# VectorE's scan without a loop, a split end, and C coefficients by transpose and copy, in a gated state-space block

**Profile.** The page is one execution under the profiler, slowest core; times in us unless marked ns, Lnnn a source line. Parts: engine busy times, 40 slices in busy tenths (PEclk is TensorE's granted clock), DMA queues, the critical chain, the costliest instruction groups (busy, mean ns, idle before and its releaser), DMA issues.

```text
span 696.2 us, 17194 instructions
## 1 busy us (share of the span) xinstructions
PE 642.3 (92%) x4465; PEld 424.0 (61%) x4465; DVE 655.2 (94%) x2113; ACT 542.7 (78%) x1345; POOL 119.3 (17%) x229
## 2 busy tenths in 40 slices
PE   8799999999999999999999999999999999987965
PEld 6667666666665666666566666656666665643532
DVE  5557999999999999999999999999999999999993
ACT  4577888987878798787879878787988878887550
POOL 0112133111111121111112111111211111132100
PEclk9989999999999999999999999999999999999795
DMA  5489986767787666778867677786667778667500
GB/s 142 138 215 231 232 211 172 208 169 185 188 211 198 176 183 173 181 188 211 205 169 185 172 180 191 208 207 175 182 167 183 193 203 218 166 163 179 144 8 8
DMA packets 75051, 123.93 MB, mean 178 GB/s; under 512 B 8544, under 2 KB 21112, under 8 KB 75016
## 3 DMA queue, kind: packets, MB, share of 16 engines
q1 hardware_dynamic: 75024, 123.62, 69.0%
HBM read 110.97 MB, written 12.58 MB: 177 GB/s over the span
## 4 chain that ended last, share of the span: by engine, by line
DVE 66%; issue 22%; PE 2%; ACT 2%; DVEq 0%; POOL 0%; ACTq 0%; POOLq 0%
DVE pre L571 43%; DVE h L579 22%; DVE yg L587 1%; PE pv L458 1%; ACT xv L759 1%; PE py L425 0%; PE pv L455 0%; ACT zx L730 0%; ACT xnT L711 0%; PE pv L445 0%; PE pv L380 0%; ACT xh L704 0%; DVEq L651 0%; ACT ygT L771 0%; PE pv L363 0%
## 5 line engine op out<-in xcount | busy, mean ns | idle before, releaser
L571 DVE SCALAR_TENSOR_TENSOR pre<-h,ad,xv 128x256 f32<-128x256 f32 x768 | 338.1, 480 | 11.1 <-ACT xv L759 10.9
L759 ACT ACTIVATE xv<-xv,bc 128x512 f32<-128x512 f32 x384 | 272.9, 747 | 0.0
L579 DVE TENSOR_SCALAR h<-pre 128x256 f32<-128x256 f32 x1024 | 254.7, 290 | 0.1
L425 PE MATMUL py<-h,cw 128*32 128x512 f32 x1024 | 138.2, 612 | 23.7 <-DVE h L579 23.6
L347 PEld LDWEIGHTS pc<-diag,xr 128*128 128x128 f32 x1024 | 122.6, 193 | 26.7 <-issue 25.1
L347 PE MATMUL pc<-diag,xr 128*128 128x128 f32 x1024 | 134.1, 280 | 1.4 <-ACT xr L670 1.2
L571 DVE SCALAR_TENSOR_TENSOR pre<-h,ad,pv 128x256 f32<-128x256 f32 x256 | 110.8, 473 | 5.7 <-issue 3.2
L730 ACT ACTIVATE zx<-pv,cols 128x48 f32<-128x48 f32 x248 | 52.5, 364 | 62.8 <-PE pv L380 62.8
L923 POOL TENSOR_SCALAR ad<-th,acol 128x16 f32<-128x16 f32 x32 | 18.6, 581 | 348.0 <-ACT th L741 338.7
L336 PEld LDWEIGHTS pg<-xt,win 128*128 128x128 f32 x512 | 59.7, 191 | 23.2 <-issue 22.5
L336 PE MATMUL pg<-xt,win 128*128 128x128 f32 x512 | 65.3, 281 | 0.5 <-ACT sg L765 0.5
(11 more groups left out here) (81 smaller groups left out, 658.0 us busy)
## 6 DMA issues: line engine op xcount, KB each, us to landing
xv<-xn_scratch SPq DMA_DIRECT2D x384, 256.0 KB, 4.8
xn_scratch<-xn SPq DMA_DIRECT2D x32, 256.0 KB, 2.1
xt<-in_xT SPq DMA_DIRECT2D x32, 128.0 KB, 2.1
xtb<-in_xT SPq DMA_DIRECT2D x32, 128.0 KB, 2.1
out<-fin SPq DMA_DIRECT2D x32, 128.0 KB, 1.7
win<-in_w_in SPq DMA_DIRECT2D x2, 512.0 KB, 5.1
wout<-in_w_out SPq DMA_DIRECT2D x1, 512.0 KB, 6.5
rows<-in_rows SPq DMA_DIRECT2D x1, 100.0 KB
```

Source lines behind the costliest of these rows:

```text
L425: mm = pe.matmul(py[k % 2][32 * q:32 * q + 32, :], c_of[:, 128 * r + 32 * q:128 * r + 32 * q + 32], h[:, (4 * r + q) % 8, :], start=False, ...
L571: dve.scalar_tensor_tensor(out=pre[:, half], in0=h[:, (s - 1) % 8, half], scalar=ad[k % 2][:, s:s + 1], in1=v[:, half], op0=ALU.mult, op1= ...
L579: dve.tensor_scalar(h[:, s % 8, half], pre[:, half], -CLIP, CLIP, ALU.max, ALU.min).then_inc(s_h[e], 1)
L759: act.activation(xv[j][:, n, :], xv[j][:, n, :], ACT.Copy, scale=bc[j][:, 0, s:s + 1]).then_inc(s_v, 1)
```

**Old kernel.**

| what | before |
|---|---|
| time, median of 3 runs | 697.72 us |
| profiled execution: its time / its span | 698.05 us / 696.2 us |
| VectorE busy | 655.2 us (94%) |
| TensorE matmul busy | 642.3 us (92%) |
| ScalarE busy | 542.7 us (78%) |
| GpSimd busy | 119.3 us (17%) |
| VectorE idle, waiting for ScalarE's xv (all of it before 70 us) | 10.9 us in 7 times |
| granted TensorE clock, 137 to 600 us / 655 to 680 us / 680 to 696.2 us | 1.00 / 0.90 / 0.52 |

**Task.**

```python
xr, gate = jnp.split(x @ W_in.T, 2, axis=-1)            # x (8, 512, 256), 512 inner channels
xr = xr + t_emb[:, None, :]
xc = silu(causal_conv_4_taps(xr) + b_conv)
xn = (xc - mu) / jnp.sqrt(var + 1e-05) * ln_g + ln_b
Bm, Cm, dt = jnp.split(xn @ W_xproj.T, 3, axis=-1)      # 16 states
dt = jnp.tanh(dt @ W_dt.T + b_dt) * 0.01
Ad = 1.0 + dt * -jnp.tanh(A_log)
Bd = Bm * jnp.minimum(jnp.linalg.norm(xn, axis=-1, keepdims=True), 1.0)
def step(h, inputs):                                    # 512 steps, one after the other
    ad, bd, xt, ct = inputs
    h = jnp.clip(h * ad[:, :, None] + bd[:, :, None] * xt[:, None, :], -10.0, 10.0)
    return (h, jnp.einsum('bd,bdh->bh', ct, h))
y = ys.transpose(1, 0, 2) + D * xn
return x + (y * silu(gate)) @ W_out.T
```

**Modification.** VectorE's program is written out for all 32 chunks, with constant wait values; the other engines keep their loops. The C part of the row coefficients is made by a TensorE transpose of the masked token coefficients (zx, kind 1) and a ScalarE copy into cw, in place of a product with tsel and GpSimd's `spread_rows`, which is dropped; bc loses its C half, and cw is now waited for ahead of the step products. In the last chunk the residual products come ahead of the last y group, the gating multiply, transposes, copy and output products go in two blocks of 256 channels, and TensorE gets products that nobody reads (`filler`): two ahead of y group 2 of the last chunk, and three ahead of its y group 3.

```diff
             def row_coef(i, k):
                 pe.wait_ge(s_zx, num(i, k, 1, 1))
-                for n in range(3):
-                    mm = pe.matmul(pv[1][:, BLK + T * n:BLK + T * n + T], zx[:, n, :, :].rearrange("p s b -> p (s b)"),
-                                   tsel, start=True, stop=True)
+                for n, kind in enumerate((0, 2)):
+                    pe.matmul(pv[1][:, BLK + T * n:BLK + T * n + T], zx[:, kind, :, :].rearrange("p s b -> p (s b)"),
+                              tsel, start=True, stop=True)
+                mm = pe.transpose(pv[1][:, TURNED], zx[:, 1, :, :].rearrange("p s b -> p (s b)"), ident[:, :])
                 mm.then_inc(s_blk, 1)
...
             def step_products(i, k, waits_xn=True):
...
                 pe.wait_ge(s_bc, num(i, k, 1, 1))
+                pe.wait_ge(s_cw, num(i, k, 1, 1))
...
+            def filler(bank, n):
+                for j in range(n):
+                    pe.matmul(bank[:, :], diag[:, 0, 0, :], win[:, 0, 0:DI], start=True, stop=True)
+
+            def last_turn(i, k, e):
+                pe.wait_ge(s_ygs, num(i, k, 1, e + 1))
+                for m in range(2 * e, 2 * e + 2):
+                    mm = pe.transpose(pv[2 - 2 * e][:, 128 * m:128 * m + 128], yg[:, 128 * m:128 * m + 128], ident[:, :])
+                mm.then_inc(s_yt, 1)
+
+            def last_out(i, k, e):
+                pe.wait_ge(s_yts, num(i, k, 1, e + 1))
+                for m in range(2 * e, 2 * e + 2):
+                    mm = pe.matmul(pv[3][:, OUT], ygT[:, m, :], wout[:, m, :], start=False, stop=(m == MT - 1))
+                if e == 1:
+                    mm.then_inc(s_o, 1)
...
                 gate(i, k, min(4, NCH - c))
+                if c == NCH - 1:
+                    filler(pc, 2)
                 y_group(i, k, 2)
...
             pair(15, 15)
+            residual(15, 1)
+            filler(pc, 3)
             y_group(15, 1, 3)
-            turn_y(15, 1, last=True)
-            project_out(15, 1, last=True)
+            for e in range(2):
+                last_turn(15, 1, e)
+            for e in range(2):
+                last_out(15, 1, e)
...
# VectorE
-            pair(0, 0)
-            pair(1, 1)
-            with dve.Fori(MAIN.start, MAIN.stop) as i:
-                pair(i)
-            pair(14, 14)
-            pair(15, 15)
-            gated(15, 1)
+            for i in range(NCH // 2):
+                pair(i, i)
+            dve.wait_ge(s_sg, NCH)
+            dve.wait_ge(s_yt, NCH - 1)
+            dve.wait_ge(s_yg, 4 * NCH)
+            for e in range(2):
+                half = slice(256 * e, 256 * e + 256)
+                dve.tensor_tensor(yg[:, half], py[1][:, half], sg[:, half], ALU.mult).then_inc(s_ygs, 1)
...
# ScalarE, in row_coef_out
-                act.activation(bc[k % 2][:, :, :].rearrange("p n t -> p (n t)"), pv[1][:, BLK:BLK + 2 * T], ACT.Copy
-                               ).then_inc(s_bc, 1)
+                act.activation(bc[k % 2][:, :], pv[1][:, BLK:BLK + T], ACT.Copy).then_inc(s_bc, 1)
+                if from_chunk(i, k, 2):
+                    act.wait_ge(s_yg, num(i, k, 4, -4))
+                act.activation(cw[k % 2][:, :, 0:128].rearrange("p r (q n) -> p r q n", q=4)[:, :, :, 0:NB],
+                               pv[1][:, TURNED].rearrange("p (q r n) -> p r q n", q=4, r=4), ACT.Copy).then_inc(s_cw, 1)
...
# ScalarE, at the end
-            y_by_channel(15, 1)
+            act.wait_ge(s_o, NCH - 1)
+            for e in range(2):
+                act.wait_ge(s_yt, NCH + e)
+                act.activation(ygT[:, 2 * e:2 * e + 2, :].rearrange("p m n -> p (m n)"),
+                               pv[2 - 2 * e][:, 256 * e:256 * e + 256], ACT.Copy).then_inc(s_yts, 1)
             output(15, 1)
...
# GpSimd
-            def spread_rows(i, k):
-                pool.wait_ge(s_bc, num(i, k, 1, 1))
-                if from_chunk(i, k, 2):
-                    pool.wait_ge(s_yg, num(i, k, 4, -4))
-                pool.tensor_tensor(cw[k % 2][:, :, 0:128].rearrange("p r (q n) -> p r q n", q=4)[:, :, :, 0:NB],
-                                   bcast(bc[k % 2][:, 1, :].rearrange("p (r q) -> p r q", r=4), 3, NB),
-                                   bcast(bcast(rowmask[:, :], 1, 4), 1, 4), ALU.mult).then_inc(s_cw, 1)
```

More of the change, by code:

```diff
@@ L131, in build @@
         th = sb("th", [128, T])
-        bc = [sb(f"bc{j}", [128, 2, T]) for j in range(2)]
+        bc = [sb(f"bc{j}", [128, T]) for j in range(2)]
         ad = [sb(f"ad{j}", [128, T]) for j in range(2)]
@@ L150, in build @@
         pg = psum("pg")
-        Z, BLK, OUT = slice(0, 48), 64, slice(0, 256)
+        Z, BLK, TURNED, OUT = slice(0, 48), 64, slice(128, 256), slice(0, 256)
         s_first = sem("s_first")
@@ L438, in gate, with turn_y @@
                 mm.then_inc(s_gate, 1)
-            def turn_y(i, k, last=False):
+            def turn_y(i, k):
                 pe.wait_ge(s_ygs, num(i, k, 1, 1))
-                if not last:
-                    pe.wait_ge(s_pre[1], num(i, k, T, T + 3))
+                pe.wait_ge(s_pre[1], num(i, k, T, T + 3))
                 for m in range(MT):
@@ L446, in turn_y, with residual @@
                 mm.then_inc(s_yt, 1)
-            def project_out(i, k, last=False):
-                pe.wait_ge(s_yts, num(i, k, 1, 1))
+            def residual(i, k):
                 if from_chunk(i, k, 1):
                     pe.wait_ge(s_fin, num(i, k))
-                if not last:
-                    pe.wait_ge(s_pre[1], num(i, k, T, T + 4))
                 for kt in range(KT):
@@ L456, in project_out @@
                               start=(kt == 0), stop=False)
+            def project_out(i, k):
+                pe.wait_ge(s_yts, num(i, k, 1, 1))
+                pe.wait_ge(s_pre[1], num(i, k, T, T + 4))
+                residual(i, k)
                 for m in range(MT):
@@ L738, in row_coef_out @@
                 if from_chunk(i, k, 2):
-                    act.wait_ge(s_cw, num(i, k, 1, -1))
                     act.wait_ge(s_v, num(i, k, COPIED, -COPIED))
-                act.activation(th[:, :], pv[1][:, BLK + 2 * T:BLK + 3 * T], ACT.Tanh, bias=bdt).then_inc(s_th, 1)
-                act.activation(bc[k % 2][:, :, :].rearrange("p n t -> p (n t)"), pv[1][:, BLK:BLK + 2 * T], ACT.Copy
-                               ).then_inc(s_bc, 1)
+                act.activation(th[:, :], pv[1][:, BLK + T:BLK + 2 * T], ACT.Tanh, bias=bdt).then_inc(s_th, 1)
+                act.activation(bc[k % 2][:, :], pv[1][:, BLK:BLK + T], ACT.Copy).then_inc(s_bc, 1)
[3 more added lines that the diff above has]
+                               pv[1][:, TURNED].rearrange("p (q r n) -> p r q n", q=4, r=4), ACT.Copy).then_inc(s_cw, 1)
             def round_weights(i, k):
@@ L758, in scale_v @@
                 act.wait_ge(s_xv[j][n], turn(i, k, 16, 16))
-                act.activation(xv[j][:, n, :], xv[j][:, n, :], ACT.Copy, scale=bc[j][:, 0, s:s + 1]).then_inc(s_v, 1)
+                act.activation(xv[j][:, n, :], xv[j][:, n, :], ACT.Copy, scale=bc[j][:, s:s + 1]).then_inc(s_v, 1)
             def gate_silu(i, k):
@@ L822, in pair @@
                     steps(i, k, 4 if fixed is None else 2 * fixed + k)
-            act.wait_ge(s_zero, 1)
+            act.wait_ge(s_zero, 3)
             act.activation(sg[:, 0:64], h[:, 7, 0:64], ACT.Silu)
@@ L938, in roots @@
                     cap_root(i, k + 2)
-                if c + 1 < NCH:
-                    spread_rows(i, k + 1)
                 if c + 3 < NCH:
@@ L954, in _ @@
             decay(0, 0)
-            pool.wait_ge(s_zero, 3)
-            spread_rows(0, 0)
             norm_root(0, 1)
@@ L959, in _ @@
             decay(0, 1)
-            spread_rows(0, 1)
             norm_root(0, 2)
```

**Predicted.** VectorE was taken as the bound: number of chunks times its chunk period, plus a start and an end. The sum 697.7 - 9 - 5 + 1 - 3.5 = 681.2 was rounded to 682 us for TensorE's limit, range 677.5 to 688.

**Effect.** New time over old: 0.9715, so faster.

The changed kernel takes 677.56 us (median of four runs, 677.31 to 677.72) against 697.42 us before in the same rounds (696.37 to 698.58): 19.9 us less, ratio 0.9715, 95% interval 0.9698 to 0.9731. The profiled execution took 677.31 us, its span is 675.5 us, 20.7 us less than the span before.

What follows compares the result with a forecast made beforehand.

Steps and rivals of the forecast that it cites:

- The loop: VectorE's looped chunks: two take 40.55 us against 39.78 us written out, so writing out twelve turns saves about 9 us.
- the waits with register values: VectorE's looped steps: the part of the 0.77 us per two chunks that is not an issue gap at the turn.
- GpSimd's multiply: GpSimd's 128x128 multiply for cw, once per chunk: it lengthens a pair of VectorE clips; removing it saves 5 us over 31 chunks.
- the 0.24 us: VectorE's scan, once per chunk: a pair of clips takes 0.72 instead of 0.48 us while GpSimd's multiply for cw runs.
- getting in each other's way: VectorE and GpSimd during the cw multiply: the forecast's reading of the 0.24 us, said to go with the multiply.
- The extra copy on ScalarE: ScalarE, about 0.4 us per chunk: shows only at the start, where VectorE waits for ScalarE, plus 1 us.
- The end: Last chunk: fillers hold TensorE's clock, residual leaves the path, halves overlap; 9.2 us falls to about 4.5, counted as minus 3.5 us.
- a hold-up of near 1 us: Last chunk: residual and three fillers, about 4 us of TensorE, do not quite fit ahead of the last y group and delay it.
- TensorE was feared not to follow a period of 19.7 us: All chunks: TensorE, 19.4 us busy per chunk, may not keep up everywhere; the sum of 681.2 became 682 us.
- The rival: Long written-out program starves VectorE of instructions: 0.75 us per formerly looped chunk, 24 chunks lose 18 us, 700 us; slower given 0.04.
- the 14 forecast: VectorE's chunks: the 9 us saved by writing out the loop and the 5 us saved by dropping GpSimd's multiply, taken together.

**Why the forecast of 682 us was on the right side and 4.4 us too high.**

**The main cause is the chunk period of VectorE, and the mechanism was right.** The forecast held that VectorE is the bound in nearly the whole span, so that what shortens its chunk shortens the kernel. Over the 24 chunks that were looped, the period went from 20.27 to 19.73 us, 12.8 us in all; with the written-out chunks beside them that is 13.7 of the 20.7 us by which the span shrank. Two things make it up: VectorE's hardware loop is gone, and so is a GpSimd multiply that held one VectorE instruction in every chunk. The shorter end gives 5.0 us more, and the start 2.0 us.

**The loop, forecast as 9 us from 40.55 against 39.78 us for two chunks: right.** With the loop put back alone the changed kernel took 685.93 us, 8.4 us more; with only the loop written out in the kernel before it took 8.8 us less (689.65 against 698.41 us). In the profiles the looped chunks account for 7.8 and 8.5 us of that. In the first of them VectorE sits idle for up to 0.29 us at each turn, and the chunk with the turn is 0.34 us longer than the other: that is about half. The rest is spread over the steps. That it comes from the waits with register values, as the forecast said, was not tested apart from the loop.

**GpSimd's multiply, forecast as 5 us: right, and for the stated reason.** With the multiply back in use the changed kernel took 683.01 us, 5.5 us more. With a multiply of the same form into a tile that nobody reads it took 683.24 us, 5.7 us more, so what costs is the multiply running beside VectorE and not anything that waits for its result. The price of one is 0.17 us beside the written-out program (4.14 us in 24 chunks) and 0.21 us in the loop (486.43 against 481.42 us for 24 chunks), so the 0.24 us by which one pair of clips was longer overstates it a little; the 5 us come out of 31 times 0.17, while 0.24 us for the looped chunks would have made it 7. What the forecast called getting in each other's way reads as a full wait: beside 120 multiplies one VectorE instruction, a scan product (h times ad plus v) or a clip, ends a fixed 0.28 or 0.15 us after the multiply does. A product that began 0.37 us before the multiply's end takes 0.65 us and one that began 0.45 us before it takes 0.73 us, which fits an instruction that stands still until then. In "SBUF — State Buffer", section "Who interferes with whom", the Trainium skill says that VectorE instructions with two SBUF inputs contend with a GpSimd instruction that reads SBUF. It calls the ports that they share an exclusive lock: whoever issues first has them for its whole instruction, and the other fully blocks. The trace agrees with both: the held scan product, whose h and xv lie in SBUF, takes 0.65 instead of 0.48 us and ends 0.28 us after the multiply. A clip, which has one SBUF input, was held in the same way, 0.52 instead of 0.28 us. The loss is only 0.17 to 0.24 us for a multiply of 0.48 to 1.08 us because the held instruction began only 0.36 to 0.45 us before the multiply's end.

**The extra copy on ScalarE, forecast to cost 1 us at the start: wrong.** The copy into cw takes 0.37 us (11.7 us for 32), near the 0.4 us estimated, but little of it reached the path. In the start TensorE waits 0.8 us for this copy before chunk 0's products, where it waited 0.5 us for the copy into bc, and VectorE waits 2.6 us for those products instead of 2.5. Behind that nothing is lost: with TensorE's granted clock at 1.00 in the start, chunk 0 to chunk 1 takes 26.17 us in the changed kernel (25.92 to 52.09) and 26.32 us in the kernel with only the loop written out, which lacks the copy. The step that failed was taking a wait of VectorE for ScalarE in the start as proof that ScalarE's own work was what made it late: with and without the copy VectorE waits 8.3 us for xv there when the clock is 1.00, and 10.9 us in the kernel before, whose clock was at half for part of it.

**The start's 2.0 us that nobody forecast goes with TensorE's clock.** In the profile before, the granted clock was 0.77 from 30 to 34 us and 0.50 from 34 to 38 us, after TensorE had sat idle for 2.9 us up to 31.0 us waiting for ScalarE's xh; chunk 0 to chunk 1 took 28.87 us, 2.7 us more than after the change, of which 0.7 us is offset by an earlier chunk 0 (25.18 against 25.92 us). The same dip and 28.6 to 29.6 us are in the profiles of the kernel with the loop back and the one with GpSimd's multiply back; the other four have 1.00 there and 26.2 to 26.3 us. TensorE had the same idle time of 2.9 us in the profile after, without the dip. The runs of the changed kernel lie within 0.4 us, those of the kernel before within about 2.7 us (696.23 to 698.9), as a dip in some executions would give. The mean granted clock of the single runs fits: with the loop back it was 0.990 and 0.988 in the runs of 685.08 and 685.32 us, and 0.983 in those of 686.54 and 687.24 us. Whether the change makes the dip rarer or it was chance is open.

**The end, forecast as 3.5 us less: mechanism right, size 1.5 us too small.** With the end as before the kernel took 682.68 us, 5.1 us more. Without the unread products it took 680.2 us, 2.6 us more, the last y group back from 1.07 to 1.94 us and the output products from 1.99 to 3.55 us; so they hold the clock, and that is half of the gain. The earlier residual and the two blocks, not tried apart, give the other half by these medians, 2.5 us, and 1.2 us by the profiled ends. In "TensorE: Matmul & The Clock Gate", section "What's actually happening", the Trainium skill puts it so: "the default state is throttled, and activity releases the throttle"; the granted clock from 655 to 670 us, 1.00 with the products and 0.84 without them, agrees. The path from the last y group to the last product came out at 4.7 us where it was 9.2, near the 4.5 us forecast. What failed was a hold-up of near 1 us: residual and three unread products were counted at 4 us of TensorE, but ran from 664.40 to 667.69 us, 3.3 us, and ended 0.5 us before the last y group could start. The remaining 0.5 us of the 1.5 is the last store, 2.7 us from its issue to the end of the span before and 2.2 us after, which no term held and no run explains.

**TensorE was feared not to follow a period of 19.7 us, which put 0.8 us on the forecast: wrong.** It follows a period of 19.73 us, busy 273.3 of 280 us between 300 and 580 us, and VectorE was busy for 279.88 us of them.

**The rival, that the long VectorE program starves for instructions: did not happen.** VectorE has no idle time put down to issue in the whole profile after, where it had 3.2 us before, though one of the two instruction queues moved 0.25 MB instead of 0.13. The 0.75 us per chunk at which the forecast priced this rival came from no row.

So 1 us for the start, 1.5 at the end and 0.8 for TensorE were given away, and the clock at the start added 2 us that no term held; the chunks gave 0.3 us less than the 14 forecast. That is 5.0 us between the two profiled executions. The medians lie 0.8 us closer together than these two (19.9 against 20.7 us), and the median before is now 697.42 instead of 697.7 us, which leaves the miss of 4.4 us. The measured time lies 0.06 us inside the lower bound of the range, 677.5 us; that it lies inside at all is luck.

**What to carry to other kernels.**

When one engine is over 94% busy, price its hardware loop by comparing looped with written-out chunks in the same trace: here 0.65 to 0.77 us per turn of two chunks, on an engine whose idle time was almost nil, and only 3.2 us in all of it showed as a gap. Look also at what stretches single instructions of that engine: a 0.2 us bulge at a fixed place in each chunk, matched by time with a GpSimd instruction, was worth 5.5 us in 31 chunks, and moving the work to an engine with slack got it back. To see what such a bulge is, compare the end of the long instruction with the end of the one beside it: where it began at different distances and still ends at a fixed one, it waited. At the end of a program, where TensorE waits for a chain, products that nobody reads kept its clock at full for 2.6 us of gain; check that they end before the work that they would hold up.

**What the runs showed of the hardware that was not expected.**

- VectorE instructions beside GpSimd's 128x128 multiply are not slowed in proportion: one of them ends 0.28 us (product) or 0.15 us (clip) after the multiply, beside 120 multiplies in four profiles, as if it stood still until then.
- The multiply itself took 0.48 to 0.61 us where it held a clip and 0.65 to 1.08 us where it held a product, nearly always. GpSimd's 128x16 instruction for ad went from a mean of 581 ns to 1175 ns by the change, at no cost to the kernel, and without a longer VectorE instruction of more than 0.01 us beside it.
- The loop's cost adds to the multiply's: 8.4 us without the multiply, 8.8 us with it, 7.8 and 8.5 us of it in the looped chunks.
- The same idle time of TensorE in the start (2.9 us) was followed by a stretch at half the clock in three of eight profiles and by no change of clock in five.
- The last store, the same in all kernels, took 2.7 us from its issue to the end of the span in two of eight profiles and 2.2 us in six.
